# The row term of the first half of a graph layer: one column of TensorE products, or a sum on VectorE over a spread row

## The edit

The first half's row term is no longer made by 24 TensorE instructions with one moving column. VectorE copies the row-term column of M from the accumulator into 128 equal columns per chunk (`row_bc`, kept in memory of `normed[0]`), TensorE multiplies them with the identity, so that each partition holds the whole row of 384 (`row_bc_ps`), and VectorE multiplies that row with each tile of x as it lies in memory and sums along it (`row_sum`). The first half of x in that layout is loaded ahead of two small bias loads. GpSimd's bias adds come in two groups: each tile of the first half behind its row sum, the second half's four behind the first half's attention weights. `wo_hi` is formed on ScalarE, behind the second half's `xT_hi`, instead of on VectorE. The product M issues high by high first and low parts as they come, for the first two chunks.

```diff
--- before.py
+++ after.py
@@ -103,6 +103,7 @@
         y_sb = [sb(f"y_sb{g}", [P, TILES, YW]) for g in range(GROUPS)]
         normed = [sb(f"normed{g}", [P, TILES, HID]) for g in range(GROUPS)]
         w2n_sb = normed[-1][:, 0:KC, :]
+        row_bc = normed[0][:, 0, :].rearrange("p (k n) -> p k n", n=P)
         products = sb("products", [P, HID])
         z_last = sb("z_last", [P, KC, TOK])
         h_sb = sb("h_sb", [P, KC, TOK])
@@ -111,6 +112,7 @@
         h_lo = [sb(f"h_lo{g}", [P, KC, TOK], F32R) for g in range(GROUPS)]
         res = sb("res", [P, TILES, HID])
         row_term = sb("row_term", [P, TILES])
+        row_sum = sb("row_sum", [P, TILES])
         neg_mask = sb("neg_mask", [P, GROUPS, TILES, NODES])
         row_kept = sb("row_kept", [P, TILES, NODES])
         row_mask = sb("row_mask", [P, TILES, NODES])
@@ -159,7 +161,7 @@
         row_ps = ps("row_ps", [P, TILES, 512])
         m_ps = col_ps[:, :, 0:YW]
         z_ps = (row_ps[:, 1:TILES, :], col_ps)
-        row_term_ps = row_ps[:, 0, 0:TILES]
+        row_bc_ps = row_ps[:, 0, 0:HID]
         c1_row_ps = att_ps[:].rearrange("p t n -> p (t n)")[:, 0:HID]
 
         c12_sum_ps = att_ps[:, TILES - 1, NODES:NODES + KC]
@@ -203,7 +205,7 @@
 
         z_done, z_ready = sem("z_done"), sem("z_ready")
         y_done, y_ready = sem("y_done"), sem("y_ready")
-        row_term_done = sem("row_term_done")
+        row_bc_ready, row_bc_done, row_sum_ready = sem("row_bc_ready"), sem("row_bc_done"), sem("row_sum_ready")
         row_ready = sem("row_ready")
         rel_done = sem("rel_done")
         neg_mask_ready = sem("neg_mask_ready")
@@ -292,9 +294,10 @@
             sp.dma_start(adj_sb[:].rearrange("p g t n -> p g (t n)"),
                          adj.rearrange("g p t n -> p g (t n)")).then_inc(adj_in, 16)
             sp.dma_start(wo_sb[:], wo_w).then_inc(wo_in, 16)
+            sp.dma_start(xb[0][:], xn[0]).then_inc(xn_in[0], 16)
             sp.dma_start(gcn_b_sb[:], gcn_b).then_inc(gcn_b_in, 16)
             sp.dma_start(wo_b_sb[:], wo_b.partition_broadcast(P)).then_inc(wo_b_in, 16)
-            for g in range(GROUPS):
+            for g in range(1, GROUPS):
                 sp.dma_start(xb[g][:], xn[g]).then_inc(xn_in[g], 16)
             for n in range(GROUPS * TILES):
                 g, t = divmod(n, TILES)
@@ -349,11 +352,18 @@
 
             pool.wait_ge(wo_b_in, 16)
 
-            pool.wait_ge(first_attnT_ready, 2 * (NODES // SQUARE) ** 2)
-            for g in range(GROUPS):
-                pool.wait_ge(xn_in[g], 16)
-                for t in range(TILES):
-                    nc.gpsimd.tensor_tensor(xb[g][:, t, :], xb[g][:, t, :], wo_b_sb[:], ALU.add).then_inc(xb_ready, 1)
+            def bias_tile(g, t):
+                nc.gpsimd.tensor_tensor(xb[g][:, t, :], xb[g][:, t, :], wo_b_sb[:], ALU.add).then_inc(xb_ready, 1)
+
+            for t in range(TILES):
+
+                pool.wait_ge(row_sum_ready, t + 1)
+                bias_tile(0, t)
+
+            pool.wait_ge(attn_ready, 2)
+            pool.wait_ge(xn_in[1], 16)
+            for t in range(TILES):
+                bias_tile(1, t)
             for n in range(GROUPS * TILES):
                 t = n % TILES
                 pool.wait_ge(var_ready, n + 1)
@@ -409,6 +419,9 @@
             for c in range(KC):
                 nc.scalar.activation(xT_hi[1][:, c, :], xT_sb[1][:, c, :], ACT.Identity).then_inc(x_hi_ready, 1)
 
+            act.wait_ge(wo_in, 16)
+            nc.scalar.activation(wo_hi[:], wo_sb[:], ACT.Identity).then_inc(wo_hi_ready, 1)
+
             def z_part(g, c):
 
                 act.wait_ge(z_done, KC * g + c + 1)
@@ -518,6 +531,7 @@
                 nc.vector.tensor_tensor(m_lo[:, c, :], m_ps[:, c, 0:HID], m_hi[:, c, :].bitcast(F32),
                                         ALU.subtract).then_inc(m_lo_ready, 1)
             nc.vector.tensor_copy(row_col[:], m_ps[:, :, HID:HID + 1]).then_inc(row_col_ready, 1)
+            nc.vector.tensor_copy(row_bc, m_ps[:, :, HID:HID + 1].to_broadcast([P, KC, P])).then_inc(row_bc_ready, 1)
 
             dve.wait_ge(row_col_ready, 1)
             nc.vector.tensor_copy(gcn_hi[:, :, HID:HID + 1], row_col[:]).then_inc(row_hi_ready, 1)
@@ -540,10 +554,17 @@
                     dve.wait_ge(w2c1_ready, c)
                 nc.vector.scalar_tensor_tensor(out=products[:], in0=c1_row_ps, scalar=1.0, in1=w2n_sb[:, c, :],
                                                op0=ALU.mult, op1=ALU.mult, accum_out=w2c1[:, c:c + 1]).then_inc(w2c1_ready, 1)
+            dve.wait_ge(row_bc_done, 1)
+            dve.wait_ge(xn_in[0], 16)
+            for t in range(TILES):
+                if t == 0:
+                    dve.wait_ge(w2c1_ready, KC)
+                else:
+                    dve.wait_ge(row_sum_ready, t)
+                nc.vector.scalar_tensor_tensor(out=products[:], in0=row_bc_ps, scalar=1.0, in1=xb[0][:, t, :], op0=ALU.mult,
+                                               op1=ALU.mult, accum_out=row_sum[:, t:t + 1]).then_inc(row_sum_ready, 1)
             dve.wait_ge(c12_sum_done, 1)
             nc.vector.tensor_reduce(c1c2[:], c12_sum_ps, AX.X, ALU.add).then_inc(c1c2_ready, 1)
-            dve.wait_ge(wo_in, 16)
-            nc.vector.tensor_copy(wo_hi[:], wo_sb[:]).then_inc(wo_hi_ready, 1)
             dve.wait_ge(adj_in, 16)
             nc.vector.tensor_reduce(type_col[:], adj_sb[:], AX.XYZ, ALU.max).then_inc(type_col_ready, 1)
 
@@ -580,8 +601,8 @@
             def row_part(g):
 
                 if g == 0:
-                    dve.wait_ge(row_term_done, 1)
-                    column = row_term_ps
+                    dve.wait_ge(row_sum_ready, TILES)
+                    column = row_sum[:]
                 else:
                     dve.wait_ge(y_ready, TILES * GROUPS)
                     column = y_sb[g][:, :, HID:HID + 1].rearrange("p t o -> p (t o)")
@@ -801,16 +822,24 @@
 
             y_by_chunk(0)
 
-            for e in range(KC):
+            for e in range(KC - 1):
                 pe.wait_ge(w2_hi_ready, e + 1)
+                pe.wait_ge(w1_hi_ready, e + 1)
+                for c in range(KC):
+                    nc.tensor.matmul(m_ps[:, c, :], w1T_hi[:, e, c * P:(c + 1) * P], w2T_hi[:, e, :], start=(e == 0), stop=False)
                 pe.wait_ge(w1_lo_ready, e + 1)
+                for c in range(KC):
+                    nc.tensor.matmul(m_ps[:, c, :], w1T_lo[:, e, c * P:(c + 1) * P], w2T_hi[:, e, :], start=False, stop=False)
                 pe.wait_ge(w2_lo_ready, e + 1)
                 for c in range(KC):
-                    o = slice(c * P, (c + 1) * P)
-                    mm = product(m_ps[:, c, :], w1T_hi[:, e, o], w1T_lo[:, e, o], w2T_hi[:, e, :], w2T_lo[:, e, :],
-                                 e == 0, e == KC - 1)
-                    if e == KC - 1:
-                        mm.then_inc(m_ps_done, 1)
+                    nc.tensor.matmul(m_ps[:, c, :], w1T_hi[:, e, c * P:(c + 1) * P], w2T_lo[:, e, :], start=False, stop=False)
+            last = KC - 1
+            pe.wait_ge(w1_lo_ready, KC)
+            pe.wait_ge(w2_lo_ready, KC)
+            for c in range(KC):
+                o = slice(c * P, (c + 1) * P)
+                product(m_ps[:, c, :], w1T_hi[:, last, o], w1T_lo[:, last, o], w2T_hi[:, last, :], w2T_lo[:, last, :],
+                        False, True).then_inc(m_ps_done, 1)
 
             pe.wait_ge(emb1_ready, 1)
             nc.tensor.matmul(c1_row_ps, emb1[:], w1e_emb_sb[:, 0:HID], start=True, stop=True).then_inc(c1_row_done, 1)
@@ -840,15 +869,13 @@
                                  k == 0, k == KC - 1)
                 mm.then_inc(z_done, 1)
 
-            def row_terms():
-
-                pe.wait_ge(row_col_ready, 1)
-                for t in range(TILES):
-                    o = slice(t * P, (t + 1) * P)
-                    for k in range(KC):
-                        mm = nc.tensor.matmul(row_term_ps[:, t:t + 1], xT_sb[0][:, k, o], row_col[:, k, :],
-                                              start=(k == 0), stop=(k == KC - 1))
-                mm.then_inc(row_term_done, 1)
+            def row_to_all():
+
+                pe.wait_ge(row_bc_ready, 1)
+                pe.wait_ge(consts_ready, 3)
+                for k in range(KC):
+                    mm = nc.tensor.matmul(row_bc_ps[:, k * P:(k + 1) * P], row_bc[:, k, :], ident[:], start=True, stop=True)
+                mm.then_inc(row_bc_done, 1)
 
             def y_tile(g, t):
                 o = slice(t * P, (t + 1) * P)
@@ -946,10 +973,10 @@
                                  start=True, stop=True).then_inc(type_row_done, 1)
 
             z_by_rows(0)
-            row_terms()
+            row_to_all()
             constant_term()
 
-            pe.wait_ge(m_lo_ready, KC)
+            pe.wait_ge(row_bc_ready, 1)
             z_chunk(1, 0)
             pe.wait_ge(c1c2_ready, 1)
             types_to_row()
@@ -958,7 +985,7 @@
             z_chunk(1, 2)
             pe.wait_ge(pad_zeroed, 3)
```

(2 more changed lines are left out.)

## The computation

```python
hi_t = h @ W1_w[:HID] + dep_emb @ W1_w[HID:] + W1_b       # per edge i, j
hj_t = h @ W2_w[:HID] + dep_emb @ W2_w[HID:] + W2_b
relevance = sum(hi_t * hj_t, axis=-1)                     # 64 x 64 for each of 128 graphs
A = softmax(where(adj, relevance, NEG), axis=2)
h_syn = relu((A @ h) @ gcn_w + gcn_b)
x = layernorm(x + h_syn @ Wo_w + Wo_b)                    # HID = 384
```

## Baseline

| | us |
|---|---|
| time, median of 3 (77.91 to 81.5) | 77.94 |
| time of the profiled execution | 76.65 |
| its span, slowest core (core 6; granted TensorE clock 0.945) | 74.5 |
| its span on core 0 (granted TensorE clock 0.971) | 72.3 |
| TensorE matmul busy on core 6 | 62.6 (84%) |
| VectorE busy | 46.6 (62%) |
| ScalarE busy | 30.1 (40%) |
| GpSimd busy | 30.8 (41%) |

### Its profile

One profiled execution on the slowest core, in us unless ns is written; L12 is line 12 of the kernel. 1 busy time (PEld: TensorE's weight loads), 2 busy tenths in 40 slices (PEclk: granted clock), 3 DMA queues, 4 the chain that ended last, 5 costly groups with the idle time before them and its releaser, 6 DMA issues.

```text
span 74.5 us, 1183 instructions; the slowest of 8 cores (71.8 to 74.5 us)
## 1 busy us (share of the span) xinstructions
PE 62.6 (84%) x419; PEld 56.6 (76%) x419; DVE 46.6 (62%) x113; ACT 30.1 (40%) x63; POOL 30.8 (41%) x41
## 2 busy tenths in 40 slices
PE   4979797599999999999999999979968999991000
PEld 4959696689788898768889999869958999990000
DVE  1011371792999605983368249999979977898500
ACT  6163802672930290030645377400343179437000
POOL 6251535451198000940000699994002690176400
PEclk9999999999999997589999999999999999999755
DMA  0979999999999900000000000000000000623740
GB/s 10 252 136 280 299 205 300 323 365 307 282 117 384 365 30 0 0 0 0 9 4 0 0 0 0 0 0 9 0 0 0 4 0 0 228 98 119 249 163 11
DMA packets 4390, 8.47 MB, mean 114 GB/s; under 512 B 605, under 2 KB 3358, under 8 KB 4382
## 3 DMA queue, kind: packets, MB, share of 16 engines
q1 hardware_dynamic: 4382, 8.36, 37.3%
HBM read 6.79 MB, written 1.57 MB: 112 GB/s over the span
## 4 chain that ended last, share of the span: by engine, by line
PE 49%; DVE 16%; DMA 11%; ACT 5%; SPq 5%; issue 4%; POOL 3%; POOLq 0%; DVEq 0%
DMA w1T_sb<-in_w21T_dram 11%; PE col_ps L770 7%; PE col_ps L771 6%; DVE h_lo L605 6%; PE col_ps L772 5%; PE col_ps L885 5%; PE row_ps L849 3%; DVE h_hi L601 3%; PE row_ps L831 3%; PE row_ps L826 3%; PE row_ps L827 3%; PE att_ps L865 2%; PE row_ps L772 2%; PE row_ps L771 2%; PE row_ps L770 2%
## 5 line engine op out<-in xcount | busy, mean ns | idle before, releaser
L356 POOL TENSOR_TENSOR xb<-xb,wo_b_sb 128x384 f32<-128x384 f32 x8 | 9.5, 1219 | 9.2 <-issue 9.2
L363 POOL TENSOR_TENSOR rstd<-var_eps,minus_half 128x1 f32<-128x1 f32 x8 | 4.6, 585 | 11.0 <-DVE var_eps L647 11.0
L496 DVE TENSOR_TENSOR xT_lo<-xT_sb,xT_hi 128x512 fp32r<-128x512 f32 x3 | 2.4, 802 | 7.0 <-ACT xT_hi L397 7.0
L605 DVE TENSOR_TENSOR h_lo<-h_sb,h_hi 128x512 fp32r<-128x512 f32 x6 | 6.3, 1056 | 0.4 <-ACT h_hi L441 0.2
L421 ACT ACTIVATE expd<-masked,neg_max 128x64 f32<-128x64 f32 x8 | 2.7, 337 | 7.6 <-DVE neg_max L556 7.6
L885 PE MATMUL col_ps<-attnT,y_sb 128*128 128x128 f32 x48 | 5.7, 275 | 0.0
L885 PEld LDWEIGHTS col_ps<-attnT,y_sb 128*128 128x128 f32 x48 | 5.6, 192 | 0.0
L437 ACT ACTIVATE h_sb<-col_ps,gcn_b_sb 128x512 f32<-128x512 f32 x6 | 4.1, 688 | 3.1 <-PE col_ps L885 3.1
L348 POOL TENSOR_TENSOR wo_lo<-wo_sb,wo_hi 128x1152 fp32r<-128x1152 f32 x1 | 2.7, 2701 | 5.7 <-DVE wo_hi L546 5.7
L345 POOL TENSOR_TENSOR xT_lo<-xT_sb,xT_hi 128x512 fp32r<-128x512 f32 x3 | 3.8, 1292 | 3.1 <-ACT xT_hi L410 3.1
L391 ACT ACTIVATE y_sb<-row_ps 128x384 f32<-128x384 f32 (+1 forms) x8 | 3.7, 487 | 3.4 <-PE row_ps L772 3.4
(11 more groups left out here) (113 smaller groups left out, 176.3 us busy)
## 6 DMA issues: line engine op xcount, KB each, us to landing
xb<-in_xn_dram SPq DMA_DIRECT2D x2, 768.0 KB, 13.5
out_dram<-normed SPq DMA_DIRECT2D x8, 192.0 KB, 2.1
xT_sb<-in_xT_dram SPq DMA_DIRECT2D x3, 256.0 KB, 5.3
xT_sb<-in_xT_dram SPq DMA_DIRECT2D x1, 768.0 KB, 9.2
gcn_sb<-in_gcn_w_dram SPq DMA_DIRECT2D x3, 192.0 KB, 4.9
w2T_sb<-in_w21T_dram SPq DMA_DIRECT2D x3, 192.0 KB, 8.2
w1T_sb<-in_w21T_dram SPq DMA_DIRECT2D x3, 192.0 KB, 8.1
normed<-in_w2n_dram SPq DMA_DIRECT2D x1, 576.0 KB, 7.7
```

The costliest lines, as they stand in the source:

```text
L356: nc.gpsimd.tensor_tensor(xb[g][:, t, :], xb[g][:, t, :], wo_b_sb[:], ALU.add).then_inc(xb_ready, 1)
L363: nc.gpsimd.tensor_tensor(rstd[:, t:t + 1], var_eps[:, t:t + 1], minus_half[:, t:t + 1], ALU.pow).then_inc(rstd_ready, 1)
L605: nc.vector.tensor_tensor(h_lo[g][:, c, :], h_sb[:, c, :], h_hi[g][:, c, :].bitcast(F32), ALU.subtract).then_inc(h_lo_ready, 1)
```

## Expected

TensorE was taken to bound the kernel where the change acts; shorter row-term work, splits of h freed of bias adds and an earlier start, less VectorE's sums, gave 2.5 us (up to 4 where the clock fell): 75.2 us, range 73.6 to 77.0.

## Measured

The edit saved 4.8% of the run time.

| | before | after |
|---|---|---|
| time, median of 10, us | 77.92 (76.31 to 82.28) | 72.96 (72.62 to 73.65) |
| after over before | | 0.952, 95% interval 0.945 to 0.959 |
| span, slowest core of the profiled execution | 74.5 | 71.1 |
| span, fastest core | 71.8 | 69.0 |

The change makes the kernel faster by 4.8% (4.1% to 5.5%). The ratio leaves out the slower executions, and so it is a smaller gain than that of the two medians (6.4%); in most executions of the first four experiments, groups of cores had a granted clock near 0.8 from the first weights on, in the kernel before too, and there I read the cores whose mean clock is above 0.9.

A forecast was written before the change was run, and what follows sets the result against it.

The forecast's parts named there:

- the likeliest case: Whole kernel: 75.2 us, with a chance of 0.76 for faster by over 2%.
- the clock: TensorE behind the one-column matmuls: core 6's clock at 0.50, matmuls 0.43 us instead of 0.23; total gain there up to 4 us.
- the gain of that stage on such a core: First half's relevance, where the clock fell before: it comes 2.2 us earlier.
- the start of the program: Product of the weights at the front: it starts 0.2 us earlier.
- TensorE's matmuls, 2.0 us less: First half's row term: 24 matmuls, 2.57 us, become three with 128 columns, about 0.6 us.
- The price on VectorE, a wait of 1.2 us: Ahead of the type maximum: four sums and an accumulator read each, 2.7 us together; TensorE waits about 1.2 us.
- The net gain of the stage at a steady clock: First half's relevance, where the clock held: it comes 0.8 to 1.0 us earlier.
- The splits of h without the bias adds beside them, 1.5 us: VectorE's splits of h end near 47.2 us instead of 50.3; second transposes start about 1.5 us earlier.
- The limit is TensorE: Behind the splits of h: TensorE, busy to 49.7 us and then with three output tiles (4.8 us), becomes the limit.
- The strongest way to the other side, slower transposes: Second half's bias adds beside VectorE's eight transposes (2.65 us): if these double, 2.6 us of gain go, time 78.0 us.
- wo's cast fits the idle time of ScalarE: wo's cast, moved to ScalarE, fits its idle time before the w2c1 sums; no gain given for it.

The follow-up runs named there:

- the first four experiments: Changed kernel with bias adds late, 74.92 us; row term as 24 one-column matmuls, 81.68; those with 128 equal columns, 79.31; wo's high part on VectorE, 75.8 to 76.8.

## Afterwards

### Why the gain was larger than the likeliest case

**What makes the kernel faster.** Two stretches became shorter, and in both the cause was shown by putting one part back. (1) The first half's row term stood on the critical chain as 24 matmuls of one column, 2.57 us, and behind them the granted clock of TensorE fell from 1.00 to 0.50 on half of the cores of the profiled execution. With the row term back on TensorE, the stretch from the end of z to the end of the relevance took 7.0 us instead of 5.9 where the clock held and 8.6 where it fell. So the clock cost 1.6 us on a core where it fell, more than the 1.1 us that the matmuls cost over what replaced them. With 128 equal columns in place of the one, and about the same 2.6 us for the 24 matmuls, the clock fell behind them on none of 16 cores of two kernels, where it had fallen on 9 of 16 with one column; in the kernel before, this change alone took the time from 79.04 to 76.85 us. (2) GpSimd's bias adds ran beside VectorE's splits of h and doubled them; with the adds put back there, the low parts took 1.38 instead of 0.69 us and the stretch up to the second transposes 14.0 instead of 12.5 us, 1.5 us of the whole. By cores, the span falls by 2.85 us where the clock held before (72.15 to 69.30) and by 5.1 us where it fell (74.40 to 69.30). The time is that of the slowest core, and in the profiled execution of before the four slowest were the four where it fell.

**The step that missed.** The forecast was 75.2 us out of a sum of 2.5 us at a steady clock and up to 4 us where it fell before; the measured median is 72.96 us, 0.6 us below the range of 73.6 to 77.0 us, while the ratio of the two kernels, 0.952, makes 74.2 us of the 77.94 us named at the start (73.7 to 74.8), inside it. The mechanisms of the two gains came as forecast; what wo's cast is worth did not. The terms that were mis-sized: the clock, little of which is in the 75.2 us (2.7 us under the time before), where the cores on which it fell were the slowest ones of the trace, and their whole gain was 5.1 us and not up to 4; the gain of that stage on such a core, forecast as 2.2 us and measured as 2.6; and the start of the program, forecast as 0.2 us and seen as 0.3 to 0.7 us, for which no cause is shown (with the old order of M's products put back alone, z ended at 25.9 us, but kernels with the new order ended it at 25.35 to 25.8 and one with the old at 25.6).

**TensorE's matmuls, 2.0 us less.** The forecast was about 0.6 us for the three spreading matmuls in place of 2.57; they take 0.68. Right.

**The price on VectorE, a wait of 1.2 us.** Four sums begin as the spread row is done and take 2.4 us, forecast 2.7; TensorE then waits about 1.0 us for the type maximum. The net gain of the stage at a steady clock was forecast as 0.8 to 1.0 us and is 1.07 us.

**The splits of h without the bias adds beside them, 1.5 us.** Measured 1.6 to 1.7 us between the two kernels and 1.5 us by putting the adds back alone. The limit is TensorE, as forecast: after its second relevance it goes straight to the output tiles. The Trainium skill (SBUF — State Buffer, Who interferes with whom) says that a VectorE instruction with two inputs in SBUF contends with a GpSimd instruction that reads SBUF, and one with at most one such input, outside the two-port modes, does not. The traces agree: the low part with two such inputs goes from 0.69 to 1.38 us beside the adds; the row sum, whose other input is the accumulator, stays at 0.56 us.

**The strongest way to the other side, slower transposes.** The fear was that the second half's bias adds would double VectorE's eight transposes and cost 2.6 us. It did not come about. The eight transposes have one input each, and they take 2.65 us with the adds beside them and without.

**wo's cast fits the idle time of ScalarE.** It does (1.17 us at 23.5 us, ahead of the sums for w2c1), but the forecast gave this part no worth. It has much: with the cast back on VectorE the kernel took 75.8 to 76.8 us, about 3 us more. In that trace wo's low part and the bias adds follow each other on GpSimd beside the mask and the softmax, the row term of four values takes 2.26 us and ends with wo's low part, and the first h part comes 2.6 us later. In the kernel before, wo's low part was there too and the row mask's product took 2.30 us, but the adds came late and TensorE's relevance ended later. By this trace the cast's place is what lets the adds come early; whether it is worth anything with late adds was not run.

### What to carry to other kernels

Price a run of narrow matmuls by the clock after it too: ask for the granted clock of every core in the stretch behind it, and try the same matmuls with more columns: here 24 took 2.57 us with one column and 2.68 with 128. When work of GpSimd is moved out from beside one VectorE stretch, look at what stands beside its new place, and at how many memory inputs each instruction there has; transposes, and sums over an accumulator operand, were good neighbours, the subtractions and masks were not. The count of inputs is not all: the casts of h have one, and took 0.94 and 1.17 us beside the adds instead of 0.43. When the time is that of the slowest of eight cores, take the sum from the slow cores of the trace.

### What the runs showed of the hardware that was not expected

The fall of the clock behind back-to-back matmuls: TensorE was busy for 2.80 of 2.80 us in the window ahead of it, on core 6 of the kernel before, as on core 0, where the clock held. These are the two kernels' windows there, core 6 of before and core 0 with 128 columns in the changed kernel:

```profile
26.00:28.80 2.80, 2.80 (x28) 2.80 (x27) 0.00 (x0) 2.01 (x4) 0.00 (x0) 1.00 0.07 26
```

```profile
26.00:28.80 2.80, 2.80 (x28) 2.80 (x26) 0.00 (x0) 2.15 (x4) 0.80 (x1) 1.00 0.00 0
```

The busy column is the same on both; the columns moved by each matmul differ, one on core 6 and 128 on core 0. What decides between cores that fall and cores that hold behind the same one-column matmuls (in the kernel before four and four) was not tried. The Trainium skill (TensorE: Matmul & The Clock Gate, What's actually happening) says that the gate follows how busy TensorE has recently been. The busy column of these traces cannot confirm that: it reads 2.80 of 2.80 us ahead of both.

A granted clock of 0.81 exists too, beside 1.00 and 0.50. The windows of core 2 with the one-column row term in the changed kernel:

```profile
18.00:25.50 7.50, 7.50 (x30) 6.09 (x29) 6.57 (x18) 3.68 (x6) 5.85 (x4) 0.81 0.91 257
...
30.50:33.00 2.50, 2.50 (x7) 1.66 (x6) 1.87 (x4) 0.00 (x0) 2.50 (x3) 0.50 0.00 0
...
36.00:50.00 14.00, 14.00 (x74) 13.20 (x74) 7.58 (x20) 6.88 (x17) 3.90 (x4) 0.81 0.01 2
```

It comes for groups of cores. In this execution cores 2, 3, 6 and 7 have it, and keep it to their last matmul but for the fall to 0.50; in the trace of the kernel before with 128 columns it ended at about 24 us on two cores and at about 31 us on two others, where it came back at about 63 us. A core at 0.81 fell to 0.50 behind the one-column matmuls as well and came back to 0.81. What sets that level was not tried.
